# Storing part of a convolution tile first and adding the rest in memory, with small products moved behind the key product

**Profiler page.** One profiled execution on the slowest core, in us unless ns is written; L12 is line 12 of the kernel. 1 busy time (PEld: TensorE's weight loads), 2 busy tenths in 40 slices (PEclk: granted clock), 3 DMA queues, 4 the chain that ended last, 5 costly groups with the idle time before them and its releaser, 6 DMA issues.

```text
span 1869.2 us, 26758 instructions
## 1 busy us (share of the span) xinstructions
PE 1760.6 (94%) x9712; PEld 1401.2 (75%) x9712; DVE 1464.0 (78%) x2139; ACT 1066.5 (57%) x1833; POOL 208.0 (11%) x94
## 2 busy tenths in 40 slices
PE   2978999999999999999999999999999999998998
PEld 1867887787877788777887788778787778887554
DVE  5674488887888778878887868888788777888797
ACT  0555677546865577646775567754686535553221
POOL 2000011110111011011011011111011101111111
PEclk9999999999999999999999999999999999999999
DMA  7552255324443435434443425532443332332242
GB/s 276 165 171 83 69 197 209 135 100 179 177 156 139 164 139 197 175 119 150 179 170 128 164 104 197 209 136 99 180 177 134 138 133 80 141 119 96 98 155 102
DMA packets 58736, 277.51 MB, mean 148 GB/s; under 512 B 6640, under 2 KB 9968, under 8 KB 42224
## 3 DMA queue, kind: packets, MB, share of 16 engines
q1 hardware_dynamic: 57024, 274.75, 40.2%
q10 hardware_dynamic: 1584, 1.05, 0.2%
HBM read 207.62 MB, written 67.11 MB: 147 GB/s over the span
## 4 chain that ended last, share of the span: by engine, by line
PE 73%; DVE 16%; ACT 5%; issue 5%; DMA 1%; SPq 0%; DVEq 0%; ACTq 0%; POOL 0%; POOLq 0%
PE conv_ps L512 11%; PE conv_ps L513 11%; PE conv_ps L514 11%; PE wide_ps L574 10%; PE gram_ps L613 9%; PE conv_ps L560 5%; PE wide_ps L583 4%; PE wide_ps L590 4%; PE gram_ps L642 4%; PE gram_ps L640 3%; DVE win_lo L1078 2%; DVE points L1073 2%; DVE e_block L935 1%; DVE stage L1123 1%; ACT x_parts L765 1%
## 5 line engine op out<-in xcount | busy, mean ns | idle before, releaser
L512 PE MATMUL conv_ps<-win_hi,wc_hi 128*128 128x512 f32 x1056 | 487.9, 462 | 0.0
L513 PE MATMUL conv_ps<-win_lo,wc_hi 128*128 128x512 f32 x1056 | 425.4, 403 | 0.0
L514 PE MATMUL conv_ps<-win_hi,wc_lo 128*128 128x512 f32 x1056 | 424.7, 402 | 0.0
L752 ACT ACTIVATE xt<-wide_ps 128x512 f32<-128x512 f32 x256 | 151.9, 593 | 431.7 <-PE wide_ps L583 430.8
L1190 POOL TENSOR_TENSOR diffs<-x_tile 128x1024 f32<-128x1024 f32 x64 | 189.8, 2966 | 1345.9 <-ACT near_sb L789 1345.7
L613 PEld LDWEIGHTS gram_ps<-xt,et 128*128 128x128 f32 x2048 | 249.5, 191 | 16.7 <-issue 5.7
L783 ACT ACTIVATE win_hi<-points 128x1024 fp32r<-128x1024 f32 x176 | 187.4, 1065 | 126.0 <-DVE points L1054 43.7
L574 PE MATMUL wide_ps<-x_ring,wk_now 128*128 128x512 f32 x512 | 246.2, 604 | 12.6 <-DVE wk_now L926 12.6
L613 PE MATMUL gram_ps<-xt,et 128*128 128x129 f32 x2048 | 253.5, 275 | 3.9 <-issue 2.3
L513 PEld LDWEIGHTS conv_ps<-win_lo,wc_hi 128*128 128x128 f32 x1056 | 202.4, 192 | 60.2 <-issue 26.1
L512 PEld LDWEIGHTS conv_ps<-win_hi,wc_hi 128*128 128x128 f32 x1056 | 202.1, 191 | 60.5 <-issue 24.4
(11 more groups left out here) (156 smaller groups left out, 2320.7 us busy)
## 6 DMA issues: line engine op xcount, KB each, us to landing
x_ring<-in_x SPq DMA_DIRECT2D x128, 512.0 KB, 5.9
out<-stage SPq DMA_DIRECT2D x64, 1024.0 KB, 4.8
x_pair<-in_x SPq DMA_DIRECT2D x114, 512.0 KB, 4.4
x_tile<-in_x SPq DMA_DIRECT2D x48, 1152.0 KB, 5.0
x_tile<-in_x SPq DMA_DIRECT2D x16, 1088.0 KB, 4.8
points<-in_x SPq DMA_DIRECT2D x6, 512.0 KB, 10.9
x_tile<-in_x SPq DMA_DIRECT2D x4, 512.0 KB, 12.6
x_tile<-zeros SPq DMA_DIRECT2D x16, 64.0 KB, 4.9
```

Of the source, the lines that this page charges most:

```text
L512: pe.matmul(ps_out, w_hi, m_hi, start=start, stop=False)
L513: pe.matmul(ps_out, w_hi, m_lo, start=False, stop=False)
L514: return pe.matmul(ps_out, w_lo, m_hi, start=False, stop=stop)
L752: act.activation(xt[:, s % 2, SUB * h:SUB * (h + 1), 1:GRAM], xt_ps.rearrange("n (s c) -> n s c", c=CH), ACT.Identity).then_inc(xt_ready, 1)
```

**Starting point.**

- median of 3 runs: 1869.99 us (1866.81 to 1871.17)
- the profiled execution: 1870.94 us, span 1869.2 us
- TensorE (PE) busy: 1760.6 us, 94%
- VectorE (DVE) busy: 1464.0 us, 78%
- ScalarE (ACT) busy: 1066.5 us, 57%
- GpSimd (POOL) busy: 208.0 us, 11%
- TensorE busy from 100 to 200 us of the span: 83.98 of 100 us
- TensorE busy from 200 to 1700 us: 94.5 to 100 us of each 100
- TensorE busy from 1700 to 1750 us: 41.25 of 50 us
- share of the 16 DMA engines in queue 1: 40.2%
- `sum_low` (L1120), `sum_high` (L1123): 64 each, 1220 ns each

**Computes.**

```python
# x: (8, 128, 128, 128) float32
def layer0(x):            # linear attention on the group-normalised image, plus x
    qkv = einsum('bchw,oc->bohw', gn(x), w_qkv)
    k = softmax(k, axis=pixels)
    context = einsum('bhdn,bhen->bhde', k, v)
    out = einsum('bhde,bhdn->bhen', context, q)
    return x + einsum('bchw,oc->bohw', out, w_out) + b_out

def layer1(x):            # 3x3 convolution on the group-normalised image, plus x
    return x + conv3x3(gn(x), weight)
```

**Patch.**

- `sum_low` and `sum_high` go. `far_sum` grows from two to four rows of each quad; ScalarE fills the other two (`far_rows`: 4 times the first two), and the sync queue stores all four in the output. Then GpSimd issues a second transfer (`send`), which adds `stage` to the output in memory. `far_sums` of the next tile waits for the first store to land; `send` waits for it too.
- In the events of a block, the first chain product of a block moves behind the next block's key product and the first eviction, the mean and the variance of the next image move from the second half of their block to the first, and the second half of the composing moves behind the moments. The mean no longer waits for the sum of moments. The scaling of the key weights moves ahead of the last eviction. In the first image the maximum and the exponential of the next block come earlier.
- In the last image, pair 2 is split; pair 0 alone stays native.

```diff
-NATIVE_UNITS = (0, 1, 4, 5)
+NATIVE_UNITS = (0, 1)
...
-        out += [] if first else [("sum_low", t - 1)]
...
-        out += [] if first else [("sum_high", t - 1)]
+        out += [] if first else [("send", t - 1)]
...
-        out += [("take_near", t)]
+        out += [("take_near", t), ("far_rows", t)]
...
-        out += [("row_end", t), ("edge", t), ("sum_low", t), ("sum_high", t)] if last else []
+        out += [("row_end", t), ("edge", t), ("send", t)] if last else []
...
         out += [("turn", s, 0)]
-        if chained:
-            chain(3 * b)
         if composes:
             out.extend(compose_events(p, (0, 1, 2)))
         out += [("key", s + 1)] if s + 1 < ALL_BLOCKS else []
+        out += [("max", s + 1)] if q == 0 else []
         out += [("evict", s, 0)]
-        if composes:
-            out.extend(compose_events(p, (3, 4, 5)))
-        else:
+        out += [("exp", s + 1)] if q == 0 else []
+        if chained:
+            chain(3 * b)
+        if q + 1 < IMAGES:
+            out += {12: [("mean", q + 1), ("deviation", q + 1)], 13: [("variance", q + 1), ("eps", q + 1)]}.get(b, [])
+        if not composes:
             work(0)
         out += moment_events(q, b)
         out += [("second", p)] if b == 0 and p >= 0 else []
+        if composes:
+            out.extend(compose_events(p, (3, 4, 5)))
         out += [("turn", s, 1)]
         if chained:
             chain(3 * b + 1)
-        if q + 1 < IMAGES:
-            out += {12: [("mean", q + 1), ("deviation", q + 1)], 13: [("variance", q + 1), ("eps", q + 1)]}.get(b, [])
-        out += [("max", s + 1)] if s + 1 < ALL_BLOCKS else []
+        out += [("max", s + 1)] if q and s + 1 < ALL_BLOCKS else []
+        out += [("scale_key", q + 1)] if q + 1 < IMAGES and b == 14 else []
         out += [("evict", s, 1)]
...
-        far_sum = sb("far_sum", [CH, QUADS, 2, WIDTH])
+        far_sum = sb("far_sum", [CH, QUADS, 4, WIDTH])
...
-                        sp.dma_start(out[p, :, t * TILE_ROWS * WIDTH:(t + 1) * TILE_ROWS * WIDTH],
-                                     stage[:, t % 2].rearrange("c t r w -> c (t r w)")).then_inc(stage_free[t % 2], 16)
+                    elif what == "far_rows":
+                        sp.wait_ge(far_rows_made, at[0] + 1)
+                        sp.dma_start(rows_of(out, at[0]), far_sum.rearrange("c t r w -> c (t r w)")).then_inc(far_stored, 16)
...
-                        pe.wait_ge(cov_added, moments_before(at[0] - 1, 12))
+                        pe.wait_ge(gram_added, BLOCKS * (at[0] - 1) + 12)
...
+                    elif what == "far_rows":
+                        act.wait_ge(far_summed, at[0] + 1)
+                        act.activation(far_sum[:, :, 2:4], far_sum[:, :, 0:2], ACT.Identity, scale=P2).then_inc(far_rows_made, 1)
...
-                    dve.wait_ge(out_made, t)
+                    dve.wait_ge(far_stored, 16 * t)
...
+                    elif what == "send":
+                        t = at[0]
+                        pool.wait_ge(origin_added, t + 1)
+                        pool.wait_ge(edge_added, t + 1)
+                        pool.wait_ge(far_stored, 16 * (t + 1))
+                        pool.dma_start(rows_of(out, t), stage[:, t % 2].rearrange("c t r w -> c (t r w)"),
+                                       accum_op=ALU.add).then_inc(stage_free[t % 2], 16)
```

More of the change, by code:

```diff
@@ L180, in step_events @@
         out += [("gram", s)]
-        out += [("exp", s + 1)] if s + 1 < ALL_BLOCKS else []
+        out += [("exp", s + 1)] if q and s + 1 < ALL_BLOCKS else []
         out += [("split", s)] if b >= NATIVE_BLOCKS else []
@@ L194, in step_events @@
                 out += [("stat", q + 1, j), ("load_stat", BLOCKS * q + j + 2)]
-            out += {11: [("moments", q + 1)], 14: [("scale_key", q + 1)]}.get(b, [])
+            out += [("moments", q + 1)] if b == 11 else []
         if q == 0:
@@ L378, in build @@
         edge_added = sem("edge_added")
-        out_made = sem("out_made")
+        far_rows_made = sem("far_rows_made")
+        far_stored = sem("far_stored")
         CONSTANTS = 10
@@ L389, in taps_of, with rows_of @@
             return scratch[:, n * KSIZE * CH:(n + 1) * KSIZE * CH]
+        def rows_of(image, t):
+            p, r = divmod(t, TILES)
+            return image[p, :, r * TILE_ROWS * WIDTH:(r + 1) * TILE_ROWS * WIDTH]
         def pair_of(buf, pair):
@@ L409, in windows_split @@
                 return PAIRS * t + pair + 1
-            return PAIRS * LAST_TILE + t - LAST_TILE + 1
+            split = [n for n in range(PAIRS) if not native_pair(t, n)]
+            return PAIRS * LAST_TILE + len(split) * (t - LAST_TILE) + split.index(pair) + 1
         def weights_made(p, u):
@@ L500, in _ @@
                             load_tile(t)
-                    elif what == "sum_high":
-                        p, t = divmod(at[0], TILES)
-                        sp.wait_ge(out_made, at[0] + 1)
-                        sp.dma_start(out[p, :, t * TILE_ROWS * WIDTH:(t + 1) * TILE_ROWS * WIDTH],
-                                     stage[:, t % 2].rearrange("c t r w -> c (t r w)")).then_inc(stage_free[t % 2], 16)
+                    elif what == "far_rows":
+                        sp.wait_ge(far_rows_made, at[0] + 1)
+                        sp.dma_start(rows_of(out, at[0]), far_sum.rearrange("c t r w -> c (t r w)")).then_inc(far_stored, 16)
+            sp.wait_ge(far_stored, 16 * ALL_TILES)
             for n in range(2):
-                sp.wait_ge(stage_free[n], 16 * (ALL_TILES // 2 + 1))
+                sp.wait_ge(stage_free[n], 16 * (ALL_TILES // 2))
         @block.tensor
@@ L627, in moment_product @@
                     pe.wait_ge(chain_in, CHAIN * q + 2)
+                elif follower == 12 and q + 1 < IMAGES:
+                    pe.wait_ge(dev_ready, q + 2)
                 elif follower <= LAG and q:
@@ L726, in _ @@
                 act.dma_start(taps_of(n), src).then_inc(conv_weights_loaded, 16)
-            for n in range(2):
-                act.sem_inc(stage_free[n], 16)
             act.wait_ge(constants_set, CONSTANTS)
@@ L1094, in near_sums @@
                 dve.wait_ge(near_taken, t + 1)
-                dve.wait_ge(stage_free[t % 2], 16 * (t // 2 + 1))
+                if t >= 2:
+                    dve.wait_ge(stage_free[t % 2], 16 * (t // 2))
                 product = rows(conv_ps[:, 0, :])
@@ L1114, in edge @@
                                   ALU.add).then_inc(edge_added, 1)
[L1116 to L1124, removed]
             def step(q):
                 tile_work = {"differences": differences, "far": far, "weighted": weigh, "near": near, "ends": ends, "low": low,
-                             "far_sums": far_sums, "near_sums": near_sums, "origin": origin, "edge": edge, "sum_low": sum_low,
-                             "sum_high": sum_high, "fold": fold, "root": root, "max": running_max, "add_gram": add_gram,
+                             "far_sums": far_sums, "near_sums": near_sums, "origin": origin, "edge": edge, "fold": fold, "root": root, "max": running_max, "add_gram": add_gram,
                              "add_cov": add_moments, "split": part_low, "second": take_second, "pivot": pivot, "moments": take_moments,
```

**Outcome.** New time over old: 1.024, so slower.

The kernel after takes 1914.09 us (median of 4 runs, 1910.06 to 1917.3). The ratio to the kernel before is 1.024, with a 95% interval of 1.0225 to 1.0255: 44 us slower, where 33 us less were forecast. The two executions that the profiles show, 1908.2 and 1869.2 us of span, lie 39 us apart.

The account below looks back on a forecast made before the run. TensorE was taken to bound the kernel. 1870 - 30 (order) - 5 (first image) - 7 (last image) + 4 (end) = 1832, plus 5 for waits that move elsewhere: 1837 us, range 1820 to 1862.

Parts of the forecast that it names:

- the limit: Whole kernel: TensorE bounds it, busy 94.5 to 100 us of each 100 between 200 and 1700 us.
- the moved products: Middle of the kernel: reordered products remove or fill TensorE's waits, 43 us in all, of which 30 us counted as gain.
- the strongest way to slower: All 64 tiles: slow or crowding accumulating transfers free sum buffers late, about 1 us each, about 1895 us; slower 0.10.
- one longer last transfer: Kernel's end: last transfer reads, adds and writes, twice to three times 3.8 us; about 4 us net loss.
- the four waits: TensorE's waits: mean for sum of moments 16.4 us, key product 12.6, sixth chain product 7.2, composing 7.0.
- the other three waits: TensorE's waits: key product for scaled weights 12.6 us, sixth chain product 7.2 and composing 7.0 for VectorE.
- a gain of 5 us: First image, TensorE idle 16 us between 100 and 200 us: earlier maximum and exponential give some 5 us.
- about 3 us: Last image and end together: about 7 us saved by splitting a pair, against about 4 us net loss at the end.
- 7 us won by it: Last image: native unit pair costs 5.16 us, split one 4.2 us on TensorE; eight tiles save about 7 us.
- the 2.4 us at the very end: Kernel's tail: two additions on VectorE leave it, 2.4 us; elsewhere nearly all their time becomes idle VectorE time.

**Why the prediction was wrong.**

It forecast 1837 us and a faster kernel; the kernel takes 1914 us. The step that failed is the price of the second transfer of each tile, the one by which GpSimd adds into memory: the sum charged it once, at the end, and put it at nothing in the middle. The prediction had the limit right (TensorE) and the sign of the moved products. As the strongest way to slower it named adding transfers that take long or crowd the loads, so that the buffers of the sums come free late, at 64 tiles and for 1895 us, with one chance in ten for slower. The crowded loads came, but not by that path: no wait of VectorE in the trace ends with a store or an adding transfer (before the far sums it waits 0.6 us in all). The loads that came late were those of the next image's statistics.

**Main cause: the adding transfer was charged to the end of the kernel alone.** The prediction counted about 4 us net for one longer last transfer. But there are 64 of them, and in the middle of the kernel one is issued within 0.3 us of a load of the next image's statistics (329.35 and 329.09 us of the span), which then lands after 12.46 us, and so for three loads in each of six images (12.1 to 13.7 us, where loads issued in the same way took 6.5 to 8.5 us in the kernel before). ScalarE, which works in order, waits 88.3 us in all for that load, and behind it stand the moments, the evictions and so TensorE: between the first and the last image's chain it is idle for 21.0 us more than before, and busy for 13.7 us more with the same products. With the sums on VectorE and the single store put back the kernel takes 1866.8 us, 47 us less; with the same bytes stored a second time but not added, which leaves the first store's part out of the result, 1860.2 us; and with the adding transfer merely issued later (9.8 us after the load in the tile read), all bytes and additions kept, 1846.7 us, 23 us faster than the kernel before. This one settles it: adding in memory is not too slow in itself; it made the kernel slower where it stood, beside a load that ScalarE waits for.

The Trainium skill, in "DMA: Bandwidth & Descriptors", section "SWDGE vs HWDGE vs iDMA", says that GpSimd's transfers and those of the other engines sit in different queues inside each DMA engine, which takes from them in turn. The traces show that the two share the engines, not how they take turns: beside the adding transfer the load took 12.46 us, and 6.5 us in a tile where that transfer came after it. That an added byte takes about twice the engines' time of a stored one is shown by the runs alone: 17.7% of it against 8.7% for the same packets.

**The moved products: right in kind, 30 us reckoned, some 19 us measured.** With the sums and the first image's order put back, only the moved products and the single native pair are left, and the kernel takes 1851.2 us instead of 1870 us; between the first and the last image's chain it is 19.7 us shorter. The largest of the four waits from which the 30 us were counted was the mean's for the sum of moments, 16.4 us, and dropping it hardly paid: without the crowding, too, the mean waits 12.2 us for its moments at its new place, where it had waited 14.3 us in the same six images before. The prediction had allowed for this in kind, not in size. The gain came from the other three waits: between the chains they were 23.6 us before and are 1.1 us, against a new one of 4.8 us before a later product of the chain.

**What counts as a wait is not what it costs.** With the mean and the variance put back at their old places the kernel still took 1911.1 us: the waits of 35.9 us before the mean and 16.1 us before the transposes became 24.5 us before the mean, now for the sum of moments, and 30.6 us before the transposes. The last engine to be late is not the cause; ScalarE's list, standing before a load, is. And behind each of the six waits of about 6 us TensorE's granted clock was 0.50 for some microseconds, which the profile shows as busy time.

**The first image: a gain of 5 us forecast, a loss of 14.4 us measured.** The prediction took the earlier maximum and exponential for a shorter path. On ScalarE the exponential now stands ahead of the second eviction and waits for VectorE (4.29 us in the block shown by the trace), so that the Gram product waits for the eviction: 20.5 us in all from 50 to 290 us of the span, and 1.6 us with the old order. With the old order in the first image alone the kernel took 1899.7 us.

**The end: 8.3 us won where about 3 us were reckoned, and for another reason.** The prediction read the last image by TensorE, where a split pair takes 0.9 us less than a native one in each of eight tiles, and reckoned 7 us won by it. In that stretch VectorE is the limit as well. Some five tiles of the kernel before, and of the kernel after with the sums and the first image's order put back, so that the split pair is all that differs in this stretch (length, busy time of PE, PEld, DVE, ACT and POOL, granted clock, DMA share, GB/s):

```profile
1767.00:1841.00 74.00, 74.00 (x213) 39.26 (x212) 73.34 (x80) 15.68 (x30) 13.65 (x6) 1.00 0.34 133
```

```profile
1748.00:1822.00 74.00, 68.93 (x236) 43.24 (x234) 73.30 (x84) 20.42 (x35) 11.88 (x5) 1.00 0.34 131
```

VectorE is busy for 73.3 of 74 us in both. The split pair adds a subtraction of 1.22 us to each tile there, while another operation of VectorE (`weighted`) took 2.20 us instead of 2.91 us: with the two sums still on VectorE, a tile takes 15.25 us instead of 14.83 us, and the rest of the kernel 142.9 us instead of 142.0 us. So the 7 us did not come. Taking the two sums away brings the rest to 133.7 us. That the last stretch came out better than forecast was therefore luck: the prediction gave the sums no worth there but the 2.4 us at the very end. In the middle their worth, up to 11 us of the stretch between the two chains (1508.0 us with the sums, 1496.9 us with the adding transfer started later), was buried under the late loads. The last adding transfer itself cost about 2 us net of the two sums (from the end of the last edge sum to the end of the span 8.9 us, before 6.8 us), half of the 4 us reckoned.

What stays open: whether the later transfer and the old order of the first image together reach the sum of their gains, about 1832 us by 1846.7 less 14.4; no run shows it.

**What to carry to other kernels.**

When work is moved from an engine to a transfer, ask first what is issued at the same moment, and who waits for that: a transfer on nobody's path can still stretch the loads beside it, and an engine that works in order hands that delay to everything behind. A wait on something the next stage has done anyway can be worth more than the work saved; here one such wait was worth 67 us. And each stretch has its own limit: a saving that is idle time in the middle of a kernel can be the whole gain at its end.

**What the runs showed of the hardware.**

An adding transfer from GpSimd took 11.9 us to land in the median, and 17.7% of the 16 DMA engines' time in all, against 9.8 us and 8.7% for the same 9,216 packets without the addition; near the end, with little else in flight, it took 7.6 us, where a plain store of the same size took 4.2 us from GpSimd and 3.8 us from the sync queue. Behind 5.8 us without work TensorE's granted clock was 0.50, and its products of 512 columns, issued every 0.235 us at the full clock, started every 0.43 us; in the kernel before it was 0.50 as well, from 329 to 332 us, behind a wait of 2.3 us.
